# Second layer of a two-layer transformer: the experts' products by their weights go from VectorE to GpSimd

## The chip, the cores and the metric

The kernel runs on one core of a Trainium2 chip. The metric is the device time of one execution in microseconds. The engines are TensorE (PE: matmuls; PEld is its weight load), VectorE (DVE), ScalarE (ACT), GpSimd (POOL) and SyncE (SP, which issues DMAs). Each runs its own instructions in order, and they wait for each other by semaphores. TensorE writes to PSUM, VectorE and ScalarE read PSUM and SBUF, GpSimd works in SBUF.

## What is computed

Two layers on 32 x 256 tokens of 128 features, float32. The change is in the second. Cut to what matters:

```python
xn = _layernorm(x, axis=-1)
x = x + _L1_attn_ref(xn, ...) + _L1_ffn_ref(xn, ...)

def favor_features(data, proj):          # attention over 512 tokens, for q and k
    comb = einsum(dn, proj) - norm_sq
    comb = comb - jnp.max(comb, axis=-1, keepdims=True)
    return jnp.exp(comb) / math.sqrt(m) + EPS

for j in range(C):                       # feed-forward: C = 2 cycles, E = 6 experts, NS = 2 shared
    weights = softmax(where(sel, gate, -inf))        # sel: the top 2 of 6
    h = einsum('nh,ehi->eni', xf, exp_Wup) + exp_bup
    h = silu(einsum('eni,eij->enj', h, exp_Wg) + exp_bg) * h
    eo = einsum('eni,eih->enh', h, exp_Wdown) + exp_bdown
    combined = einsum('ne,enh->nh', weights, eo)     # weights also go in ahead of exp_Wdown
    ...                                              # + two shared experts, residual, RMS norm
```

## The kernel before, in words

The second layer (`second_block`) handles 16 groups of 512 tokens (4 tiles of 128). A group passes through two cycles of the feed-forward block. One group in one cycle is a run: 32 runs, numbered `b`. They are ordered so that two groups alternate: a loop iteration holds four runs, group A cycle 0, group B cycle 0, A cycle 1, B cycle 1. The attention features of half a group are worked out beside each run.

A run has eight slots `k`, one for each of 2 shared and 6 routed experts (steps x = 0 to 7, experts from x = 2 on). `over_runs` writes the slots out for every engine; each engine's `slot(k, prev, run, nxt, far)` gives its own work in its own order. The loop's body starts at slot 5.

One step passes through the engines like this. TensorE does `gate(x)` and `up(x)` in slot x (three matmuls each, L134 to L136). ScalarE does the tanh (L1798) and h (L1793). VectorE, in slot x + 1, does `silu(x)`: L1641 (gate from PSUM plus bias, times h), L1651 (tanh plus 1, times that), and for an expert L1656, the product by `wide_w`, the expert's weights spread over the partitions. The result `h2` goes to TensorE's `down_step(x)` (L2009, eight instructions), which stands in slot x + 2 behind `gate` and ahead of `up` and of the slot's other matmuls. For a shared expert L1647 takes the place of L1651 and L1656. I write down(x), h2(x), L1641(x) for the instruction of step x.

TensorE's other matmuls by slot, behind `up`: slot 0 the transposes of the attended values (L1977), slot 2 the projection, slot 4 the transposes of the next run's input (L1901), slot 5 keys and values (L1955, L1939) and the product for keys and queries (L1914), slot 6 router logits (L1906). In slots 0, 1, 2 and 4 a `comb` (L1923) follows for a feature.

VectorE by slot, behind `silu`: slot 0 `normalise` (L1708 to L1712, reads L1977's result), slot 1 `gather` (L1661, reads the sum of the down steps) and, for a new group, `moments` (L1728, L1732); slot 3 `finish` (L1721), `rms_norm` (four L1668) and, for a new group, `norm` (four L1737); slot 5 `values` (L1692) and `lower_rows` (L1686, reads ScalarE's L1828, which reads L1914); slot 6 the mask and `logits` (L1608). In slots 0, 1, 2 and 4 `feature` follows (maximum L1676, then subtraction L1678, both from PSUM). The `router` (L1620 to L1628) stands at the head of slot 7 and `routed` (L1633, L1635) at the head of slot 0, each ahead of `silu`.

GpSimd: in slot 5 `halve` (L1451, L1453) for the next run; for a new group `place_of` and `fetch` (L1460, L1467: rows gathered by indirect DMA) in slots 5 and 6, then `add_rows` (L1475, L1479) in slot 0 and `inverse_std` (L1443, L1445) in slot 2; the RMS factors (L1506, L1508) in slot 2; L1512 in slot 4 and L1517 in slot 7, two wide additions for the result. Nothing is fetched in two of four runs.

SyncE loads `wide_w` (three buffers for six experts), each load behind the `h2` of the expert three steps earlier, and moves the rows for the features.

`carry_wait` adds one to a semaphore `passed`, an instruction of its own behind a wait. Waits in the loop compare with a value worked out in registers.

## Time and profile before

| | |
|---|---|
| median of 3 runs | 2208.49 us (2202.17 to 2211.93) |
| profiled execution | 2197.03 us, its span 2194.9 us |
| instructions | 45538 |
| second layer | from about 975 us of the span to its end |

The page's second part, in 40 slices of 55 us, shows the layers:

```profile
PE   7123999999999995958988879889889889798897
DVE  6675888888888873438998988989989989989997
ACT  3000555555555552416655656656556556556565
POOL 3002344444444441031221230321312211302210
PEclk9985999999999997979999999999999999999999
```

A digit is the busy share of a slice in tenths. From the 19th slice on it is the second layer. PEclk is the clock granted to TensorE, in tenths of full speed.

In the timeline a row gives start, duration (from the first start to the last end of a merged group), engine, line, operation, what is written and read, the count, and in brackets the idle time of the engine just before and what ended it. VectorE's instructions overlap a little: the next may start some 0.08 us before the end of one that it doesn't depend on.

### The profile page before, as it was taken

What the parts mean: (1) busy time and instruction counts of PE and PEld (TensorE: products, weight loads), DVE (VectorE), ACT (ScalarE), POOL (GpSimd) and SP (SyncE); (2) the same over time, 40 slices, a digit from 0 to 9 for tenths busy, and PEclk for the clock granted to TensorE, in tenths of its full rate; (3) what the DMA queues carried; (4) which work ended last, traced back from release to release, by engine and by line L of the source; (5) the groups of instructions that cost most, each with busy time, mean ns of one, the idle gap of its engine ahead of it and who ended that gap; (6) DMA issues with size and microseconds to landing.
All of it is one profiled execution on the core that took longest, in us unless ns stands there. A gap on an engine that the chain in (4) does not pass through costs nothing.

```text
span 2194.9 us, 45538 instructions
## 1 busy us (share of the span) xinstructions
PE 1817.9 (83%) x12976; PEld 1351.3 (62%) x12976; DVE 1797.9 (82%) x3794; ACT 1138.9 (52%) x1822; POOL 592.0 (27%) x835
## 2 busy tenths in 40 slices
PE   7123999999999995958988879889889889798897
PEld 7111555555566554746766767667667667676675
DVE  6675888888888873438998988989989989989997
ACT  3000555555555552416655656656556556556565
POOL 3002344444444441031221230321312211302210
PEclk9985999999999997979999999999999999999999
DMA  6002333333333313622322322232323223232322
GB/s 247 14 0 66 106 106 105 102 99 103 101 107 103 108 47 105 185 68 82 95 78 83 88 74 87 85 96 76 99 74 97 78 69 91 80 91 78 102 78 68
DMA packets 162675, 198.58 MB, mean 90 GB/s; under 512 B 18704, under 2 KB 105712, under 8 KB 162272
## 3 DMA queue, kind: packets, MB, share of 16 engines
q1 hardware_dynamic: 158368, 188.17, 28.7%
q0 software_dynamic: 4160, 8.53, 1.4%
q8 instruction: 83, 1.36, 0.3%
q14 instruction: 64, 0.52, 0.1%
HBM read 125.15 MB, written 54.53 MB: 82 GB/s over the span
## 4 chain that ended last, share of the span: by engine, by line
DVE 25%; PE 18%; issue 9%; ACT 2%; DVEq 1%; DMA 1%; POOL 1%; SPq 0%; POOLq 0%; ACTq 0%
DVE s_gh L1641 6%; PE s_ps_d L2009 6%; DVE s_gh L1651 4%; DVE s_fmax L1676 3%; DVE s_h L1656 2%; PE s_ps_c L1923 1%; DVE s_cur L1737 1%; PE s_ps_u L134 1%; PE s_ps_u L136 1%; PE s_ps_u L135 1%; DVE s_cur L1668 1%; DVE s_above L1622 1%; PE s_ps_n L1955 1%; PE s_ps_c L1914 1%; ACT s_h L1793 1%
## 5 line engine op out<-in xcount | busy, mean ns | idle before, releaser
L813 DVE TENSOR_REDUCE a_mx<-a_ps_a 128x2 f32<-128x512 f32 x512 | 328.2, 681 | 73.5 <-PE a_ps_a L975 69.7
L909 ACT ACTIVATE a_ex<-a_ps_s 128x1024 f32<-128x1024 f32 x256 | 261.8, 1023 | 184.8 <-PE a_ps_s L996 181.8
L2009 PEld LDWEIGHTS s_ps_d<-pack,s_h 128*128 128x128 f32 x2048 | 266.0, 198 | 100.8 <-DVE s_h L1656 54.0
L2009 PE MATMUL s_ps_d<-pack,s_h 128*128 128x128 f32 x2048 | 295.9, 289 | 33.7 <-DVE s_h L1656 17.8
L1793 ACT ACTIVATE s_h<-s_ps_u,s_half_ub 128x512 f32<-128x512 f32 x256 | 176.2, 688 | 206.5 <-PE s_ps_u L136 206.5
L1798 ACT ACTIVATE s_th<-s_ps_g,s_half_b 128x512 f32<-128x512 f32 x256 | 174.3, 681 | 121.7 <-PE s_ps_g L136 73.1
L975 PE MATMUL a_ps_a<-a_kz,a_qs 128*128 128x512 f32 x512 | 186.9, 430 | 23.0 <-DMA a_kz<-a_ks 12.6
L1641 DVE SCALAR_TENSOR_TENSOR s_gh<-s_ps_g,s_gate_b,s_h 128x512 f32<-128x512 f32 x256 | 190.4, 744 | 13.1 <-issue 11.7
L996 PE MATMUL a_ps_s<-a_qm,a_kz 128*128 128x256 f32 x1024 | 191.1, 308 | 0.0
L134 PE MATMUL s_ps_g<-s_x_hi,s_gate_hi 128*128 128x512 f32 x256 | 124.3, 486 | 52.9 <-DVE s_gh L1641 30.8
L1011 PE MATMUL a_ps_o<-a_ex,a_vs 128*32 128x256 f32 x2048 | 163.6, 391 | 3.5 <-ACT a_ex L909 1.3
L1676 DVE TENSOR_REDUCE s_fmax<-s_ps_c 128x16 f32<-128x1024 f32 x128 | 155.3, 1213 | 6.4 <-PE s_ps_c L1923 6.3
L1678 DVE TENSOR_TENSOR s_feat<-s_ps_c,s_fmax 128x1024 f32<-128x1024 f32 x128 | 156.7, 1224 | 4.4
L996 PEld LDWEIGHTS a_ps_s<-a_qm,a_kz 128*128 128x128 f32 x1024 | 142.4, 189 | 18.7 <-issue 15.7
L1656 DVE TENSOR_TENSOR s_h<-s_gh,s_wide_w 128x512 f32<-128x512 f32 x192 | 132.9, 692 | 17.1 <-DVE s_gh L1651 12.7
L1804 ACT ACTIVATE s_feat<-s_feat 128x1024 f32<-128x1024 f32 x128 | 134.6, 1051 | 17.0 <-DVE s_feat L1678 17.0
L1506 POOL TENSOR_SCALAR s_msq<-s_msq 128x4 f32<-128x4 f32 x32 | 6.2, 194 | 505.8 <-ACT s_sq L1870 505.8
L1651 DVE SCALAR_TENSOR_TENSOR s_gh<-s_th,s_gh 128x512 f32<-128x512 f32 x192 | 136.8, 712 | 6.6
L134 PE MATMUL s_ps_u<-s_x_hi,s_up_hi 128*128 128x512 f32 x256 | 127.2, 497 | 0.0
L1923 PE MATMUL s_ps_c<-s_stack_p,s_rows 128*128 128x256 f32 x512 | 95.1, 309 | 37.9 <-DVE s_feat L1678 30.0
L975 PEld LDWEIGHTS a_ps_a<-a_kz,a_qs 128*128 128x128 f32 x512 | 89.4, 192 | 56.4 <-ACT a_full L903 19.0
L1923 PEld LDWEIGHTS s_ps_c<-s_stack_p,s_rows 128*128 128x128 f32 x512 | 70.2, 193 | 57.1 <-DVE s_feat L1678 45.5
(325 smaller groups left out, 3902.9 us busy)
## 6 DMA issues: line engine op xcount, KB each, us to landing
s_wide_w<-wide_dram SPq DMA_DIRECT2D x192, 256.0 KB, 3.4
s_rows<-kq_dram SPq DMA_DIRECT2D x96, 256.0 KB, 4.1
stack<-a_halves SPq DMA_DIRECT2D x64, 256.0 KB, 2.0
a_kz<-a_ks SPq DMA_DIRECT2D x256, 64.0 KB, 2.1
a_ks<-stack SPq DMA_DIRECT2D x96, 128.0 KB, 2.7
a_qs<-stack SPq DMA_DIRECT2D x96, 128.0 KB, 2.6
kq_dram<-s_kq_hi SPq DMA_DIRECT2D x32, 256.0 KB, 3.4
kq_dram<-s_kq_lo SPq DMA_DIRECT2D x32, 256.0 KB, 3.5
```

The costliest lines, as they stand in the source:

```text
L134: pe.matmul(out, lh, rh, start=start, stop=False)
L813: dve.tensor_reduce(mx[:, r.par, t, 4 * g + 2 * jp:4 * g + 2 * jp + 2], ps_a[place % 2][:, :].rearrange("p (h k) -> p h k", h=2), AX.X, AL ...
L909: act.activation(ex[:, u % 2], ps_s[u % 2][:, :].rearrange("p (j q) -> p j q", j=4), ACT.Exp).then_inc(exped, 1)
L975: pe.matmul(ps[:, :], qs[:, r.par, g, t * P:(t + 1) * P], kz[:, r.par, g, 2 * jp:2 * jp + 2, :], start=True, stop=True).then_inc(rows_made, 1)
L996: last = pe.matmul(ps_s[u % 2][:, j * SEQ:(j + 1) * SEQ], kz[:, b.par, g, j, kt * P:(kt + 1) * P], qm[:, g, :], start=True, stop=True)
L1641: dve.scalar_tensor_tensor(gh[:, x % 2], ps_g[x % 2][:, :], gate_b[:, x:x + 1], h[:, x % 2], ALU.add, ALU.mult).then_inc(gh_ready, 1)
L1651: dve.scalar_tensor_tensor(gh[:, x % 2], th[:, x % 2], 1.0, gh[:, x % 2], ALU.add, ALU.mult).then_inc(full_ready, 1)
L1656: dve.tensor_tensor(h2[:, x % 2], gh[:, x % 2], wide_w[:, e % WIDE, :], ALU.mult).then_inc(h2_ready, 1)
L1676: dve.tensor_reduce(fmax[:, i % 2, :], ps, AX.X, ALU.max).then_inc(f_own, 1)
L1793: act.activation(h[:, x % 2], ps_u[:, :], ACT.Identity, bias=half_ub[:, x:x + 1], scale=0.5).then_inc(h_ready, 1)
L1923: last = pe.matmul(ps_c[:, 4 * M * g:4 * M * g + 4 * M], rows[:, g, kq, tiles(t)], stack_p[:, :], start=True, stop=True)
L2009: last = pe.matmul(ps_d[:, tiles(t)], h2[:, x % 2, tiles(t)], step(x)[4], start=x == 0 and t == 0, stop=x == STEPS - 1 and t == GROUP - 1, ...
```

## The change

The product by `wide_w` leaves VectorE's `silu` and becomes `weigh` on GpSimd, at the head of the slot in which VectorE does `silu` of the same step. It waits for L1651 (`full_ready`), for the `h2` of the step before, for `wide_w`, and for the down step that last read its buffer; each wait is followed by `carry_wait`. VectorE's L1641 gets a wait for the `h2` of two steps before (its buffer `gh` is read by `weigh`), and the shared step one for the `h2` of the step before.

GpSimd's wide additions get a wait each (`beside_feature`) for the maximum of a feature: the product of `add_rows` for feature 0 in slot 0, its addition for feature 1 in slot 1, the addition L1512 for feature 3 in slot 4, and L1517, which moves from slot 7 to slot 1 of the following run, for feature 1. `moments` moves from slot 1 to slot 2. The norm becomes a `scalar_tensor_tensor` with rstd spread over 128 columns in place of a `tensor_scalar`.

```diff
+            def beside_feature(run, i):
+                pool.wait_ge(f_own, 4 * run.b + i + 1 + BASE)
+                carry_wait(core, pool)
+
+            def share_rows(r, run=None):
                 pool.wait_ge(y_in, 64 * r.group + 64)
                 carry_wait(core, pool)
-                pool.tensor_tensor(yr[:, :, :], yr[:, :, :], core.weight[:, rows].unsqueeze(2).broadcast_to([P, GROUP, P]),
+                if run:
+                    beside_feature(run, 0)
+                pool.tensor_tensor(yr[:, :, :], yr[:, :, :], core.weight[:, bass.ds(r.group * GROUP, GROUP)].unsqueeze(2).broadcast_to([P, GROUP, P]),
                                    ALU.mult).then_inc(share_ready, 1)
+            def add_rows(r, run=None):
+                rows_of = bass.ds(r.group * GROUP, GROUP)
                 pool.wait_ge(share_ready, r.group + 1 + BASE)
                 carry_wait(core, pool)
+                if run:
+                    beside_feature(run, 1)
+                pool.tensor_tensor(core.x[:, rows_of, :], core.x[:, rows_of, :], yr[:, :, :], ALU.add).then_inc(x_ready, 1)
+
+            def weigh(r, x):
+                e = x - NS
+                pool.wait_ge(full_ready, E1 * r.b + e + 1 + BASE)
+                carry_wait(core, pool)
+                pool.wait_ge(h2_ready, 8 * r.b + x + BASE)
+                carry_wait(core, pool)
+                pool.wait_ge(wide_in[e % WIDE], 32 * r.b + 16 + 16 * (e // WIDE) + BASE)
+                carry_wait(core, pool)
+                pool.wait_ge(down_made, 8 * r.b + x - 1 + BASE)
+                carry_wait(core, pool)
+                pool.tensor_tensor(h2[:, x % 2], gh[:, x % 2], wide_w[:, e % WIDE, :], ALU.mult).then_inc(h2_ready, 1)
...
             def slot(k, prev, run, nxt, far):
+                r, x = behind(k, 1, prev, run)
+                if r and x >= NS:
+                    weigh(r, x)
                 if far and far.cyc == 0:
...
                 if nxt and nxt.cyc == 0 and k == 0:
-                    add_rows(nxt)
+                    share_rows(nxt, run)
+                if nxt and nxt.cyc == 0 and k == 1:
+                    add_rows(nxt, run)
+                if k == 1 and prev and prev.cyc == 0:
+                    pool.wait_ge(written, 16 * prev.group - 16 + BASE)
+                    carry_wait(core, pool)
+                    beside_feature(run, 1)
+                    pool.tensor_tensor(res[:, prev.side], core.x[:, bass.ds(prev.group * GROUP, GROUP), :],
...
                 if k == 4 and prev and prev.cyc == 1:
...
+                    if run:
+                        beside_feature(run, 3)
...
-                if k == 7 and run.cyc == 0:
...
                 dve.wait_ge(h_ready, 8 * r.b + x + 1 + BASE)
+                dve.wait_ge(h2_ready, 8 * r.b + x - 1 + BASE)
                 dve.scalar_tensor_tensor(gh[:, x % 2], ps_g[x % 2][:, :], gate_b[:, x:x + 1], h[:, x % 2],
...
                     dve.wait_ge(down_made, 8 * r.b + x - 1 + BASE)
+                    dve.wait_ge(h2_ready, 8 * r.b + x + BASE)
...
-                dve.wait_ge(full_ready, E1 * r.b + e + 1 + BASE)
-                dve.wait_ge(wide_in[e % WIDE], 32 * r.b + 16 + 16 * (e // WIDE) + BASE)
-                dve.wait_ge(down_made, 8 * r.b + x - 1 + BASE)
-                dve.tensor_tensor(h2[:, x % 2], gh[:, x % 2], wide_w[:, e % WIDE, :], ALU.mult).then_inc(h2_ready, 1)
...
-                    dve.tensor_scalar(cur[:, r.side, 0, t, :], core.x[:, r.group * GROUP + t, :], mv[:, t, 0:1],
-                                      rstd[:, t:t + 1], ALU.subtract, ALU.mult).then_inc(xn_ready, 1)
+                    dve.scalar_tensor_tensor(cur[:, r.side, 0, t, :], core.x[:, r.group * GROUP + t, :], mv[:, t, 0:1],
+                                             rstd[:, t:t + 1].broadcast_to([P, P]), ALU.subtract, ALU.mult).then_inc(xn_ready, 1)
...
-                    if k == 1:
+                    if k == 2:
                         moments(nxt)
```

## Rows read from the trace of the kernel before

**Rows 1.** The page's first part: busy us, share of the span, instructions.
```profile
PE 1817.9 (83%) x12976; PEld 1351.3 (62%) x12976; DVE 1797.9 (82%) x3794; ACT 1138.9 (52%) x1822; POOL 592.0 (27%) x835
```

**Rows 2.** The page's groups: busy, mean ns | idle before, releaser.
```profile
L1656 DVE TENSOR_TENSOR s_h<-s_gh,s_wide_w 128x512 f32<-128x512 f32 x192 | 132.9, 692 | 17.1 <-DVE s_gh L1651 12.7
```

**Rows 3.** Timeline of VectorE, L1708 in three successive runs.
```profile
1518.29 0.25 DVE L1708 TENSOR_SCALAR s_den<-s_ps_m 128x16 f32<-128x16 f32 x2
...
1553.85 0.25 DVE L1708 TENSOR_SCALAR s_den<-s_ps_m 128x16 f32<-128x16 f32 x2
...
1593.86 0.26 DVE L1708 TENSOR_SCALAR s_den<-s_ps_m 128x16 f32<-128x16 f32 x2 [1.39 <-PE s_ps_m L1977]
```

**Rows 4.** Timeline of VectorE, the plain run from 1635.20 to 1668.84.
```profile
1635.20 0.25 DVE L1708 TENSOR_SCALAR s_den<-s_ps_m 128x16 f32<-128x16 f32 x2
...
1647.77 0.69 DVE L1651 SCALAR_TENSOR_TENSOR s_gh<-s_th,s_gh 128x512 f32<-128x512 f32 x1
1648.66 0.69 DVE L1656 TENSOR_TENSOR s_h<-s_gh,s_wide_w 128x512 f32<-128x512 f32 x1 [0.20 <-DVE s_gh L1651]
...
1649.61 1.13 DVE L1668 SCALAR_TENSOR_TENSOR s_cur<-s_acc,s_rms,pack 128x128 f32<-128x128 f32 x4
1650.66 0.74 DVE L1641 SCALAR_TENSOR_TENSOR s_gh<-s_ps_g,s_gate_b,s_h 128x512 f32<-128x512 f32 x1
1651.43 0.69 DVE L1651 SCALAR_TENSOR_TENSOR s_gh<-s_th,s_gh 128x512 f32<-128x512 f32 x1
...
1658.02 0.88 DVE L1686 SCALAR_TENSOR_TENSOR s_kq_lo<-s_ps_c,pack,s_kq_hi 128x256 fp32r<-128x256 f32 x2
...
1660.47 0.69 DVE L1656 TENSOR_TENSOR s_h<-s_gh,s_wide_w 128x512 f32<-128x512 f32 x1 [0.19 <-DVE s_gh L1651]
...
1664.99 0.69 DVE L1651 SCALAR_TENSOR_TENSOR s_gh<-s_th,s_gh 128x512 f32<-128x512 f32 x1
...
1668.84 0.25 DVE L1708 TENSOR_SCALAR s_den<-s_ps_m 128x16 f32<-128x16 f32 x2
```

**Rows 5.** View of line L2009: what ended idle time before it (us, times).
```profile
  DVE s_h L1656: 71.7, 137
```

**Rows 6.** Timeline of TensorE in the plain run.
```profile
1649.41 1.16 PE L2009 MATMUL s_ps_d<-pack,s_h 128*128 128x128 f32 x8
...
1652.91 1.16 PE L2009 MATMUL s_ps_d<-pack,s_h 128*128 128x128 f32 x8
...
1666.47 1.16 PE L2009 MATMUL s_ps_d<-pack,s_h 128*128 128x128 f32 x8 [0.49 <-DVE s_h L1656]
...
1668.16 0.60 PE L1977 MATMUL s_ps_m<-pack,s_ot 128*128 128x128 f32 x4
```

**Rows 7.** Timeline of GpSimd, 1572 to 1603.
```profile
1572.02 0.18 POOL L1460 COPY s_place<-slot 128x4 uint32 x1
...
1576.31 1.28 POOL L1453 TENSOR_TENSOR s_x_lo<-s_curt,s_x_hi 128x512 fp32r<-128x512 f32 x1
...
1583.04 1.04 POOL L1475 TENSOR_TENSOR s_yr<-s_yr,weight 128x512 f32<-128x512 f32 x1 [2.94 <-DMA s_yr<-slots_out,s_place]
1584.36 1.29 POOL L1479 TENSOR_TENSOR x<-x,s_yr 128x512 f32 x1 [0.28 <-POOL s_yr L1475]
1601.32 0.24 POOL L1443 TENSOR_SCALAR s_ve<-s_mv 128x4 f32<-128x4 f32 x1 [15.66 <-DVE s_mv L1732]
```

**Rows 8.** Timeline of VectorE beside GpSimd's L1479 and ahead of its L1443.
```profile
1584.38 1.44 DVE L1622 TENSOR_TENSOR s_above<-s_gb 128x144 f32<-128x144 f32 x1
...
1600.80 0.32 DVE L1732 BATCH_NORM_AGGREGATE s_mv<-s_stats 128x2 f32<-128x6 f32 x3 [0.20 <-issue]
```

**Rows 9.** Views of lines L1622, L1737: count: duration ns min/median/max, first and last start.
```profile
L1622 DVE TENSOR_TENSOR s_above<-s_gb x32: 299/301/1439, 983.8 to 2144.3; 128x144 f32<-128x144 f32 x32
...
L1737 DVE TENSOR_SCALAR s_cur<-x,s_mv,s_rstd x64: 332/339/1322, 975.5 to 2066.9; 128x128 f32 x56, 128x128 f32<-128x128 f32 x8
```

**Rows 10.** Timeline of TensorE at the end of the run before 1593.86.
```profile
1589.92 1.87 PE L2009 MATMUL s_ps_d<-pack,s_h 128*128 128x128 f32 x8 [0.49 <-DVE s_h L1656]
```

More of the change, by code:

```diff
@@ L1483, in head @@
                 fetch(r, range(GROUP))
+                share_rows(r)
                 add_rows(r)
@@ L1497, in slot @@
                 if nxt and nxt.cyc == 0 and k == 0:
-                    add_rows(nxt)
+                    share_rows(nxt, run)
[6 more added lines that the diff above has]
+                    pool.tensor_tensor(res[:, prev.side], core.x[:, bass.ds(prev.group * GROUP, GROUP), :],
+                                       field(core, "pb").unsqueeze(1).broadcast_to([P, GROUP, P]),
+                                       ALU.add).then_inc(res_ready, 1)
                 if k == 5 and nxt:
@@ L1511, in slot @@
                     pool.wait_ge(read[OUT], prev.b + 1 + BASE)
+                    if run:
+                        beside_feature(run, 3)
                     pool.tensor_tensor(res[:, prev.side], res[:, prev.side], cur[:, prev.side, CYCLES],
                                        ALU.add).then_inc(fin_done, 1)
-                if k == 7 and run.cyc == 0:
-                    pool.wait_ge(written, 16 * run.group - 16 + BASE)
-                    carry_wait(core, pool)
-                    pool.tensor_tensor(res[:, run.side], core.x[:, bass.ds(run.group * GROUP, GROUP), :],
-                                       field(core, "pb").unsqueeze(1).broadcast_to([P, GROUP, P]),
-                                       ALU.add).then_inc(res_ready, 1)
             over_runs(pool, head, slot)
```

3 lines of the change are left out of this document (removed).

## Prediction

> **What bounds the kernel now.** I read the page's busy shares first: VectorE 82% and TensorE 83% of the span [rows 1], so neither is the answer alone. The change touches the second layer only, which is 32 runs (a run is one group of 512 tokens through one cycle; L1656 runs 192 times for 6 experts [rows 2]). So I took that layer's timeline next and cut it where the same VectorE instruction returns. L1708 returns after 35.56, 40.01, 41.34 and 33.64 us (1518.29, 1553.85, 1593.86, 1635.20, 1668.84 [rows 3, 4]): a loop iteration of four runs takes 150.55 us. The last of these is plain (no moments, no row fetch, no loop branch), and I use it as the ruler.
>
> In the plain run VectorE has almost no gap. It falls into four stretches [rows 4]. I write L1651(x) for the second product of step x, and its end is its start plus 0.69.
> - A, end of L1651(6) 1665.68 to L1708 1668.84: 3.16.
> - B, L1708 1635.20 to the end of L1651(2) 1648.46: 13.26.
> - C, from there to L1686 1658.02: 9.56.
> - D, from there to the end of L1651(6) 1665.68: 7.66.
>
> The sum is 33.64. But TensorE is tied into the same stretches. It runs its slots in order, and in each the down projection of step x (L2009) stands ahead of `up` and of what VectorE reads next. The view of L2009 says what released it: L1656 in 137 of 192 experts' steps, 71.7 us of waiting [rows 5]. In TensorE's timeline of the plain run down(2) starts at 1649.41, 0.95 after the end of L1651(2); down(3) at 1652.91; down(6) at 1666.47 [rows 6]. In stretch A, L1977 is released by down(6) through program order, ends at 1668.76, and L1708 starts at 1668.84. So both paths through A end together: what makes h2 later there makes the run longer, and what frees VectorE gives nothing.
>
> **The change, part by part.**
>
> *Removed from VectorE:* 192 x L1656, 132.9 us busy and 17.1 us idle before it, 150.0 us at most, 4.7 a run [rows 2].
>
> *Added to GpSimd:* 192 products of two full 128x512 tiles. GpSimd's own rows: 1.04 for L1475, where one operand is a broadcast scalar, 1.28 for L1453 and 1.29 for L1479 with two full tiles [rows 7]. The new product is of the second kind: 1.28, bounds 1.04 and 1.29.
>
> The Trainium skill (GPSIMD Engine Reference, Elementwise side-by-side cycle accounting) gives 4497 ns for 2048 fp32 elements. A quarter of that, called an estimate, is 1.12; by it the three late products of a run that count below would come to 3 x 0.16 x 32 = 15 us less.
>
> *Hop.* L1656 followed L1651 on its own engine. The new product waits for a semaphore of VectorE, and four waits each followed by a `carry_wait` stand ahead of it, all behind the first. With one such wait GpSimd starts 0.20 after VectorE's result (1601.12 to 1601.32), and 0.28 after its own where an address is worked out too (1584.08 to 1584.36) [rows 7, 8]. Four: at least 0.28 if the later three are free, at most 0.28 + 3 x 0.20 = 0.88. I take 0.68, in the upper part, as none of the later three can begin before the first is through, though they need not wait themselves. h2 is then ready 0.68 + 1.28 = 1.96 after L1651's end; TensorE starts down 0.06 later (1649.35 to 1649.41), at 2.02. Now it is 0.79 to 0.95. Bounds for 2.02: 1.38 to 2.23.
>
> *Blocking.* L1622 takes 0.30 at the median and 1.44 at most [rows 9]; the long one (1584.38) lies under GpSimd's L1479 (1584.36 to 1585.65) [rows 7, 8]; one L1737 in four takes 1.32 against 0.34 [rows 9]. So a VectorE instruction with two SBUF inputs stands still while GpSimd reads SBUF. Those that read PSUM I saw nowhere lengthened (L1641 stays at 0.74 [rows 4]). Where the new product meets the first kind, VectorE loses up to 1.3.
>
> Now the stretches of the plain run:
> - A: down(6) at 2.02, then the 2.37 from 1666.47 to 1668.84 [rows 4, 6] that TensorE needs for down, up and the transposes: 4.39. Against 3.16: +1.23. VectorE's own saving vanishes in this wait. Bounds 3.75 to 4.60.
> - B: no expert product lies in it: 13.26.
> - C: after L1651(2) come L1721 and four L1668 with two SBUF inputs (1.05). L1641(3) starts at 2.20 now and would at 1.31 without the 0.89 of L1656(2) [rows 4]; but two L1668 pass, the product (0.68 to 1.96) stops the third, and two more of 0.26 follow it: 2.49. L1651(3) ends 1.46 later, at 3.95; h2(3) 1.96 after that; down(3) at 5.97. From down(3) to L1686 is 5.11 (1652.91 to 1658.02 [rows 4, 6]); it stands for down, `up`, four more groups of matmuls and ScalarE's copy, and I take it as having no slack, which is its upper bound. C = 11.08, +1.52. Without blocking TensorE sets it: 2.02 + 3.50 (down(2) to down(3)) + 5.11 = 10.63; with the cheapest hop 9.99.
> - D: 7.66 less the 0.88 that L1656(5) took (0.19 and 0.69 [rows 4]) is 6.78, then one block of the router's small instructions (L1620 to L1628) by the product of x=5, 1.0 to 1.3, and some 0.2 where L1453, now behind the product of x=4, meets L1651(5): 8.1, +0.45. Bounds 6.78 to 8.3.
>
> Plain run: 4.39 + 13.26 + 11.08 + 8.1 = 36.8, +3.2.
>
> *Queued behind the new waits on GpSimd:* in slot 5 `place_of`, two fetches and `halve` now stand behind the product of x=4, and x=5 behind all of them. From the place copy to the end of L1453 is 5.57 (1572.02 to 1577.59) [rows 7], of which 1.99 is `halve`. So in the two runs of four that fetch, h2(5) comes about 2.9 later than in the plain run; TensorE's down(5), up(7) and so L1641(7) wait for it, and the router is blocked twice. Part of this lies beside the router: I take 1.3, bounds 0 and 2.9. The fetched rows land in time as before, since `share_rows` waits for feature 0's maximum anyway. SP's loads of wide_w wait for h2 too, and are wanted three steps later: nothing.
>
> *Wide additions moved:* L1475's work goes behind feature 0's maximum, L1479's and L1517's behind feature 1's, L1512's behind feature 3's. Each then runs beside L1678, L1641 (both read PSUM), 2.0 us before the next instruction with two SBUF inputs, and takes 1.3 at most: nothing on the path. What they cost now goes: 35.56 - 33.64 = 1.9 in each fetching run (router), a further 1.4 in the 40.01 run (TensorE is late and slow at 1589.92 [rows 10], and L1708 at 1593.86 waits 1.39 for it [rows 3]), and 1.0 of what the four L1737 take (1.32 - 0.34 [rows 9]), twice of four. If the cover failed, 1.3 in half of the runs: 21 us.
>
> *Moments to slot 2, norm as a scalar_tensor_tensor:* the moments stay on VectorE's path in another slot, and the norm's form takes what L1668 of the same shape takes, 1.05 for four [rows 4], which is what four unblocked L1737 would (0.34 each, overlapping like those). Both at nothing.
>
> Runs after: plain 33.64 + 3.2 = 36.8; fetching 35.56 + 3.2 + 1.3 - 1.9 = 38.2; fetching with moments and norm 40.01 + 3.2 + 1.3 - 1.9 - 1.4 - 1.0 = 40.2; the one with moments, norm and the loop branch 41.34 + 3.2 - 1.0 = 43.5. Sum 158.7 against 150.55: +8.2 per iteration, and 31 full periods are 7.75 of them: **+64 us**. The profiled execution took 2197 (span 2194.9), so 2261 by its own time. The median of the three runs, 2208.5, is 0.5% above it. I forecast 2265, between 2261 and that plus the 11 us by which the median stands higher.
>
> **Rivals.**
> 1. *The freed VectorE wins (faster).* Place: stretches A and C. Price of the hop at its lower bound (1.38) and no blocking by the products: plain run 3.75 + 13.26 + 9.99 + 6.78 = 33.8, no gain at all, but the old blocks go: fetching 35.56 + 0.1 - 1.9 (-1.8), with moments and norm -4.2, loop run -0.9. With +0.1 that is -6.8 per iteration, -53 us: 2144. For: the collisions of today are real, and 82% busy VectorE is relieved of 150 us. Against: TensorE waited for L1656 in 137 of 192 steps [rows 5], and four carried waits at 0.28 are the least that I can argue. It turns faster where the hop is below about 1.7. Chance 0.2.
> 2. *The two cancel (within 0.5%).* A hop near 1.7 with one block a run rather than three: 2197 to 2208. Chance 0.1.
> 3. *TensorE's clock falls besides.* It would idle 0.49 + 1.23 = 1.7 us before down(6) in every run, where it idles 0.49 [rows 6]. At 1589.92, behind the router's blocks, eight L2009 take 1.87 where they take 1.16 [rows 6, 10]: the lower of its two clocks, and L1708 then waits 1.39. Once more in each of 24 further runs: +33, 2298. Against: in the plain run the clock is up though TensorE waits in it several times. Chance 0.1.
>
> The Trainium skill (TensorE: Matmul & The Clock Gate, HAM oscillation) says that a wait that returns in each stage can throttle the array anew in each stage; by that rule rival 3 is what happens; the trace shows it behind a blocked router and not in the plain run.
>
> **How the numbers follow.** The forecast has 0.6, the rivals 0.2, 0.1 and 0.1. What a measurement can tell from no change is 0.5%, 11 us. Faster 0.2 (rival 1), same 0.1 (rival 2), slower 0.7. Range: down to rival 1's, rounded to 2150, up past rival 3's 2300 to 2310 for a hop of 2.23.
>
> **What would show it.** Right: VectorE's busy time falls by some 100 us, yet the plain run is above 36; L1708 and L1686 show waits of 1 us and more for L1977 and for L1828; L2009 waits for GpSimd's product in nearly all expert steps; one L1668 of four and one router instruction take about 1.3 more; GpSimd's product starts 0.5 to 0.9 after L1651 ends; h2(5) is latest in fetching runs. Wrong: if the product starts within 0.3, or TensorE's down steps are not the last thing that L1708 and L1686 wait for, or L1668 keeps 0.34, the time is nearer to 2150 to 2200.

## Result and the profile after

The changed kernel takes 2243.08 us (median of four runs, 2241.82 to 2247.58) against 2205.33 us of the kernel before on the same chip (four runs, 2199.51 to 2211.93). The ratio is 1.0175, 95% interval 1.0145 to 1.0204: slower, by 38 us. The profiled execution took 2247.58 us, its span 2245.7, 50.8 more than before's span.

The page's first part, and its row of the clock granted to TensorE in 40 slices:

```profile
PE 1834.4 (82%) x12976; PEld 1356.6 (60%) x12976; DVE 1725.9 (77%) x3602; ACT 1143.9 (51%) x1822; POOL 834.3 (37%) x1027
...
PEclk9999999999999989969999999999999999999998
```

VectorE is 72 us less busy than in [rows 1], not the 133 us that left it: 61 us came back, as instructions that take longer. GpSimd took on 242 us. The groups of the page show the new producer and its consumer:

```profile
L2041 PE MATMUL s_ps_d<-pack,s_h 128*128 128x128 f32 x2048 | 300.8, 292 | 131.9 <-POOL s_h L1504 115.8
L1504 POOL TENSOR_TENSOR s_h<-s_gh,s_wide_w 128x512 f32<-128x512 f32 x192 | 248.2, 1292 | 414.6 <-DVE s_gh L1687 397.3
```

L1504 is the product on GpSimd (L1656 before), L2041 the down projection (L2009 before), L1687 the second product of `silu` (L1651 before). The product takes 1.29 where VectorE took 0.69 [rows 2].

The view of L2041, what ended its idle time (us, times; weight loads and matmuls counted together), and the view of the waits from 1000 to 2240 us (us in total, times, longest):

```profile
  POOL s_h L1504: 289.6, 238
```

```profile
PEld s_ps_d L2041 <- POOL s_h L1504: 173.8, 137, 3.0
...
PE s_ps_d L2041 <- POOL s_h L1504: 115.8, 101, 2.5
...
DVE s_den L1740 <- PE s_ps_m L2009: 54.3, 32, 3.5
...
DVE s_kq_lo L1718 <- ACT s_kq_hi L1860: 32.8, 31, 1.1
```

The wait of TensorE for `h2` was 71.7 us [rows 5] and is 289.6 us. Both figures, and their counts of 137 and 238, add weight loads and matmuls. In the views of waits the weight loads alone waited 54.0 us in 96 places before, and 173.8 in 137 now; the matmuls 17.8 in 41, and 115.8 in 101. It passes on: VectorE waits for the transposes in all 32 runs, 54.3 us (L1740), where it waited in 8, 10.0 us (L1708). VectorE lost work and gained waits.

I cut the plain run in the same way as before. Timeline of VectorE from L1740 to the next L1740:

```profile
1504.97 0.26 DVE L1740 TENSOR_SCALAR s_den<-s_ps_m 128x16 f32<-128x16 f32 x2 [1.84 <-PE s_ps_m L2009]
...
1517.46 0.69 DVE L1687 SCALAR_TENSOR_TENSOR s_gh<-s_th,s_gh 128x512 f32<-128x512 f32 x1
...
1518.40 2.15 DVE L1700 SCALAR_TENSOR_TENSOR s_cur<-s_acc,s_rms,pack 128x128 f32<-128x128 f32 x4
1520.48 0.74 DVE L1676 SCALAR_TENSOR_TENSOR s_gh<-s_ps_g,s_gate_b,s_h 128x512 f32<-128x512 f32 x1
...
1528.92 0.88 DVE L1718 SCALAR_TENSOR_TENSOR s_kq_lo<-s_ps_c,pack,s_kq_hi 128x256 fp32r<-128x256 f32 x2 [1.07 <-ACT s_kq_hi L1860]
...
1531.86 1.25 DVE L1654 TENSOR_TENSOR s_gb<-s_g,pack 128x24 f32<-128x24 f32 x1
...
1536.32 0.69 DVE L1687 SCALAR_TENSOR_TENSOR s_gh<-s_th,s_gh 128x512 f32<-128x512 f32 x1
...
1538.14 1.22 DVE L1687 SCALAR_TENSOR_TENSOR s_gh<-s_th,s_gh 128x512 f32<-128x512 f32 x1
...
1541.18 0.26 DVE L1740 TENSOR_SCALAR s_den<-s_ps_m 128x16 f32<-128x16 f32 x2 [1.83 <-PE s_ps_m L2009]
```

Beside it GpSimd, steps 2, 5 and 6, and TensorE, down(2), down(3), down(6) and the transposes:

```profile
1518.82 1.32 POOL L1504 TENSOR_TENSOR s_h<-s_gh,s_wide_w 128x512 f32<-128x512 f32 x1 [1.50 <-DVE s_gh L1687]
...
1531.78 1.28 POOL L1504 TENSOR_TENSOR s_h<-s_gh,s_wide_w 128x512 f32<-128x512 f32 x1 [1.17 <-DVE s_gh L1687]
1537.54 1.26 POOL L1504 TENSOR_TENSOR s_h<-s_gh,s_wide_w 128x512 f32<-128x512 f32 x1 [4.48 <-DVE s_gh L1687]
```

```profile
1520.19 1.16 PE L2041 MATMUL s_ps_d<-pack,s_h 128*128 128x128 f32 x8 [1.05 <-POOL s_h L1504]
...
1523.81 1.16 PE L2041 MATMUL s_ps_d<-pack,s_h 128*128 128x128 f32 x8
...
1538.86 1.16 PE L2041 MATMUL s_ps_d<-pack,s_h 128*128 128x128 f32 x8 [1.55 <-POOL s_h L1504]
...
1540.55 0.60 PE L2009 MATMUL s_ps_m<-pack,s_ot 128*128 128x128 f32 x4
```

One chain is to be read across the three. L1687(6) ends at 1537.01, the product starts 0.53 later, ends at 1538.80, down(6) starts at 1538.86, the transposes end at 1541.15, and L1740 starts at 1541.18, having waited 1.83. That is stretch A, 4.17. B is 13.18 (1504.97 to 1518.15), C 10.77 (to 1528.92), D 8.09 (to 1537.01), together 36.21.

And three instructions stand still under a GpSimd product: one of the four L1700 (2.15 for the four, the product from 1518.82 to 1520.14; before 1.13 [rows 4]), L1654 under step 5's, and L1687(7) under step 6's.

The 31 periods between the 32 first L1740 of a run last 1197.6 us (1033.5 to 2231.1), before 1155.1 (1026.5 to 2181.6): +42.5. A further 7.0 lies ahead of the first and 1.3 behind the last.

### The profile page after: what moved, and what is told of

It is laid out like the page before. It is cut to its first block, busy times and chain, and to the rows that moved or that the text cites. A ratio compares the mean times of both kernels' runs of the same rounds, so it can differ in the third digit from the quotient of the medians.

```text
span 2245.7 us, 46575 instructions
## 1 busy us (share of the span) xinstructions
PE 1834.4 (82%) x12976; PEld 1356.6 (60%) x12976; DVE 1725.9 (77%) x3602; ACT 1143.9 (51%) x1822; POOL 834.3 (37%) x1027
## 3 DMA queue, kind: packets, MB, share of 16 engines
q8 instruction: 79, 1.29, 0.3%
## 4 chain that ended last, share of the span: by engine, by line
PE 20%; DVE 18%; issue 10%; POOL 5%; ACT 2%; DVEq 1%; POOLq 1%; DMA 1%; ACTq 0%; SPq 0%
PE s_ps_d L2041 7%; DVE s_gh L1676 5%; POOL s_h L1504 4%; DVE s_fmax L1708 3%; DVE s_gh L1687 2%; PE s_ps_u L134 2%; PE s_ps_u L136 2%; PE s_ps_u L135 2%; DVE s_cur L1700 1%; PE s_ps_c L1955 1%; PE s_ps_n L1987 1%; ACT s_h L1825 1%; PE s_ps_c L1946 1%; DVE s_acc L1693 1%; PE s_ps_g L134 1%
## 5 line engine op out<-in xcount | busy, mean ns | idle before, releaser
L2041 PE MATMUL s_ps_d<-pack,s_h 128*128 128x128 f32 x2048 | 300.8, 292 | 131.9 <-POOL s_h L1504 115.8
L1504 POOL TENSOR_TENSOR s_h<-s_gh,s_wide_w 128x512 f32<-128x512 f32 x192 | 248.2, 1292 | 414.6 <-DVE s_gh L1687 397.3
L2041 PEld LDWEIGHTS s_ps_d<-pack,s_h 128*128 128x128 f32 x2048 | 264.8, 199 | 213.7 <-POOL s_h L1504 173.8
L1676 DVE SCALAR_TENSOR_TENSOR s_gh<-s_ps_g,s_gate_b,s_h 128x512 f32<-128x512 f32 x256 | 190.5, 744 | 16.3 <-issue 6.4
L1708 DVE TENSOR_REDUCE s_fmax<-s_ps_c 128x16 f32<-128x1024 f32 x128 | 155.7, 1216 | 27.9 <-PE s_ps_c L1955 27.7
L1687 DVE SCALAR_TENSOR_TENSOR s_gh<-s_th,s_gh 128x512 f32<-128x512 f32 x192 | 145.3, 757 | 6.6
L136 PE MATMUL s_ps_u<-s_x_lo,s_up_hi 128*128 128x512 f32 x256 | 105.6, 413 | 0.0
L135 PE MATMUL s_ps_u<-s_x_hi,s_up_lo 128*128 128x512 f32 x256 | 105.0, 410 | 0.0
```

What stands on the lines that cost most here:

```text
L1504: pool.tensor_tensor(h2[:, x % 2], gh[:, x % 2], wide_w[:, e % WIDE, :], ALU.mult).then_inc(h2_ready, 1)
L1676: dve.scalar_tensor_tensor(gh[:, x % 2], ps_g[x % 2][:, :], gate_b[:, x:x + 1], h[:, x % 2], ALU.add, ALU.mult).then_inc(gh_ready, 1)
L1687: dve.scalar_tensor_tensor(gh[:, x % 2], th[:, x % 2], 1.0, gh[:, x % 2], ALU.add, ALU.mult).then_inc(full_ready, 1)
L1708: dve.tensor_reduce(fmax[:, i % 2, :], ps, AX.X, ALU.max).then_inc(f_own, 1)
L2041: last = pe.matmul(ps_d[:, tiles(t)], h2[:, x % 2, tiles(t)], step(x)[4], start=x == 0 and t == 0, stop=x == STEPS - 1 and t == GROUP - 1, ...
```

## Experiments

Each ratio below is to the kernel before on the same chip, and its 95% interval stands in brackets. The experiments ran on several chips, on which the kernel before took 2199.5 to 2205.3 us, so medians from different chips compare only to some 5 us; the ratios take that out. So that the kernels can be laid side by side, this table gives the medians over the 31 periods of each profiled execution, cut at the same instructions. P, F, G and L are the plain run, the fetching run, the fetching run with moments and norm, and the one with moments, norm and the loop branch; A, C and D are the stretches of P (B is 13.2 to 13.4 everywhere); the clock is the granted one from 1100 to 2080 us in the view of windows, as a share of 2.4 GHz.

| kernel | median us | A | C | D | P | F | G | L | clock |
|---|---|---|---|---|---|---|---|---|---|
| before | 2205.3 | 3.15 | 9.56 | 7.66 | 33.63 | 35.55 | 40.07 | 41.59 | 0.97 |
| after | 2243.1 | 4.18 | 10.77 | 8.09 | 36.23 | 38.13 | 39.81 | 41.92 | 0.96 |
| e1_rest_only | 2154.4 | 3.15 | 9.56 | 7.66 | 33.63 | 33.67 | 37.52 | 40.33 | 0.99 |
| e2_product_only | 2241.7 | 4.2 | 10.78 | 8.08 | 36.22 | 37.10 | 39.64 | 41.77 | 0.98 |
| e3_wait_last | 2194.1 | 3.73 | 10.21 | 7.56 | 34.68 | 36.44 | 38.53 | 40.65 | 0.99 |
| e4_no_product | 2100.9 | 2.76 | 9.27 | 6.94 | 32.43 | 32.43 | 34.36 | 38.87 | 0.98 |
| e5_only_x6 | 2202.4 | 4.32 | 9.59 | 7.73 | 34.82 | 35.50 | 38.37 | 42.78 | 0.97 |
| e6_only_x7 | 2151.9 | 3.11 | 9.58 | 7.72 | 33.60 | 33.60 | 37.10 | 40.07 | 0.98 |
| e7_blocking_only | 2241.4 | 4.05 | 10.06 | 8.51 | 35.90 | 37.62 | 39.76 | 43.01 | 0.95 |
| e8_fetch_later | 2232.7 | 4.17 | 10.77 | 8.09 | 36.20 | 36.89 | 38.44 | 41.29 | 0.97 |
| e9_late_only | 2198.8 | 4.15 | 10.28 | 7.41 | 35.04 | 36.63 | 38.16 | 40.39 | 0.97 |
| e10_norm_as_before | 2151.8 | 3.15 | 9.56 | 7.66 | 33.62 | 33.66 | 37.49 | 40.04 | 0.98 |
| e11_wait_last_fetch_later | 2177.8 | 3.72 | 10.22 | 7.56 | 34.68 | 34.77 | 37.19 | 41.68 | 0.99 |

The medians of F and L hide two levels. The same kind of run is longer where the granted clock falls to 1.2 GHz in it. Two fetching runs of the changed kernel, in the view of windows (length, busy time of the engines, then the granted clock, third from the end):

```profile
1541.18:1579.30 38.12, 33.51 (x238) 26.54 (x237) 31.14 (x52) 22.92 (x41) 15.19 (x15) 0.96 0.29 84
1696.49:1733.57 37.08, 32.23 (x238) 25.48 (x237) 31.29 (x52) 22.92 (x41) 15.28 (x16) 1.00 0.32 86
```

The clock fell in seven of its eight fetching runs, and in two of its eight plain runs (37.83 at 1814.83 against 36.22). In e2 below it fell in four fetching and three plain ones. Where a kind of run is seen both ways in one kernel, the fall costs 0.7 (e7's P, 36.58 against 35.89) to 1.7 us (e8's F, 37.82 against 36.12). The kernel before has falls too (its G is at 0.96 in six of eight, e1's never), so what they make up of the 38 us was not isolated.

### The two halves of the change

**e1_rest_only** keeps the moved additions, moments and norm, and leaves the product on VectorE.

```diff
-                r, x = behind(k, 1, prev, run)      # GpSimd
-                if r and x >= NS:
-                    weigh(r, x)
...
+                dve.tensor_tensor(h2[:, x % 2], gh[:, x % 2], wide_w[:, e % WIDE, :], ALU.mult).then_inc(h2_ready, 1)
```

> The product stays on VectorE as in the kernel before; only the rest of the change is done (wide additions beside a feature's maximum, moments in slot 2, the norm's other form). My theory: the change is two opposite things, and this part is the gain. It takes away the blocks of the router (1.9 us in each fetching run), of the norm (1.0 us in two runs of four) and the late, slow TensorE behind them (1.4 us in one): 7.2 us of a loop iteration of 150.8, so about 52 to 56 us: 2150 to 2155, and the plain run stays at 33.6. Rival (the rearrangement is neutral or costs as much as it saves, the loss of the changed kernel lies in it): 2195 or more.

**e2_product_only** is the other half: the kernel before with `weigh` on GpSimd. Cut, against the changed kernel:

```diff
-                    share_rows(nxt, run)
-                if nxt and nxt.cyc == 0 and k == 1:
-                    add_rows(nxt, run)
+                    add_rows(nxt)                   # slot 0, no wait for a feature
...
-                    if k == 2:
+                    if k == 1:
                         moments(nxt)
```

> Only the product goes to GpSimd; wide additions, moments and norm stay as in the kernel before. My theory: the late h2 alone lengthens the plain run from 33.6 to 36.2 as in the changed kernel, the old blocks stay, and the fetching runs lose more: some 95 to 110 us over the kernel before, 2295 to 2315. Rival (the loss comes from the added waits and the moved additions): 2240 or less.

e1: 2154.37 us, ratio 0.9777 [0.9746, 0.9808], as expected. The fetching run falls from 35.55 to the plain run's 33.67. e2: 2241.71 us, ratio 1.0168 [1.0136, 1.02]; I had expected 2295 to 2315. This is a miss and the most useful number of the study, and it lies only 2 us above the bound that I had given the rival (the loss comes from the added waits and the moved additions, 2240 or less); that rival is out by e1, which has the moved additions and gains. The rest of the change is worth 49 us while the product is on VectorE and nothing once it is on GpSimd (2241.7 without it, 2243.1 with it). Where the clock stays up, e2 and the changed kernel are alike run by run: 36.21 and 36.22 for P, 36.99 and 37.09 for F, 39.64 and 39.66 for G.

The trace shows why. GpSimd works in order, and `weigh` stands at the head of each slot, so the additions come later without any `beside_feature`. Timelines of e2, GpSimd and VectorE:

```profile
1505.82 1.54 POOL L1533 TENSOR_TENSOR s_res<-x,pack 128x512 f32<-128x512 f32 x1
...
1583.92 1.28 POOL L1479 TENSOR_TENSOR x<-x,s_yr 128x512 f32 x1 [0.27 <-POOL s_yr L1475]
```

```profile
1582.54 1.21 DVE L1690 TENSOR_REDUCE s_fmax<-s_ps_c 128x16 f32<-128x1024 f32 x1
1583.78 1.22 DVE L1692 TENSOR_TENSOR s_feat<-s_ps_c,s_fmax 128x1024 f32<-128x1024 f32 x1
```

In the kernel before L1479 lay beside the router at the end of a fetching run [rows 7, 8]. In e2 it stands behind product(7) and starts 2.47 us into the next run (its L1722 is at 1581.45), beside instructions that read PSUM and keep their length. L1512 (e2's L1528) moved in the same way, from 16.9 to 21.0 us into its run, about where it is in the changed kernel (21.1), and the norm, in its old form, is no longer blocked. The view of e2's L1751 (count: ns min/median/max), to be held against L1737 in [rows 9]:

```profile
L1751 DVE TENSOR_SCALAR s_cur<-x,s_mv,s_rstd x64: 330/334/347, 979.4 to 2105.7; 128x128 f32 x56, 128x128 f32<-128x128 f32 x8
```

The fourth addition, L1533 (1505.82 to 1507.36), lies mostly in the 1.84 us up to 1508.25 that VectorE waits ahead of its L1722. Product(7) starts only at 1507.33, but down(7) stands behind the transposes on TensorE.

### Is it the lateness of h2, or the blocking?

**e4_no_product** leaves the product by the experts' weights out of the computation altogether: L1687's instruction writes h2. It gives the relief of VectorE with neither cost.

```diff
-                if r and x >= NS:
-                    weigh(r, x)
...
-                dve.scalar_tensor_tensor(gh[:, x % 2], th[:, x % 2], 1.0, gh[:, x % 2],
-                                         ALU.add, ALU.mult).then_inc(full_ready, 1)
...
+                dve.scalar_tensor_tensor(h2[:, x % 2], th[:, x % 2], 1.0, gh[:, x % 2],
+                                         ALU.add, ALU.mult).then_inc(h2_ready, 1)
```

> The changed kernel with the product by the weights left out altogether (the expert's L1687 writes h2 itself; the weights are still spread and loaded, and GpSimd does nothing in its place), so it computes another function. It shows what VectorE's 150 us are worth when h2 isn't late and nothing is blocked. My theory: TensorE's path then bounds stretches A (0.06 + 2.37 = 2.4) and C (about 8.7), D is 6.8, B 13.2: plain run 31.1, and with the gains of the rest about 2150 - 78 = 2070. Rival (VectorE's work alone bounds the layer): its 4.7 us a run go in full, plain run 28.9, 2000 to 2010.

2100.94 us, 0.9528 [0.9497, 0.9558]; expected 2070, a miss: A, C and D are all longer than I had worked out (2.76, 9.27, 6.94). Taking 4.7 us of VectorE's work out of each run shortens the plain run by only 1.2 (33.63 to 32.43), though h2 even comes earlier. An offload without any price could have won about 53 us over e1.

**e9_late_only** also leaves that product out, but puts in its place, behind the same four waits, a GpSimd memset as long as the product, which only then announces h2. It has the lateness without GpSimd reading SBUF.

```diff
-                pool.tensor_tensor(h2[:, x % 2], gh[:, x % 2], wide_w[:, e % WIDE, :], ALU.mult).then_inc(h2_ready, 1)
+                pool.memset(spare[:, :], 0.0).then_inc(h2_ready, 1)      # spare is 128x1408
...
-                dve.scalar_tensor_tensor(gh[:, x % 2], th[:, x % 2], 1.0, gh[:, x % 2],
+                dve.scalar_tensor_tensor(h2[:, x % 2], th[:, x % 2], 1.0, gh[:, x % 2],
```

> The changed kernel with the product left out: the expert's L1687 writes h2 itself, and GpSimd, behind the same four waits, only clears a spare tile of 128x1408 (about 1.27 us, it reads nothing) and then tells TensorE that h2 is there. It computes another function. It has the lateness and the relief; whether it blocks VectorE depends on whether a GpSimd instruction that only writes does. My theory (only reading blocks): A stays at 4.2, C falls from 10.8 to about 10.4 and D from 8.1 to 6.9, plain run 34.7 and not 36.2, about 2196. Rival (any GpSimd instruction blocks): the changed kernel's 2243 within 8 us. Against e4_no_product (2101) the difference is the price of the lateness alone.

**e7_blocking_only** is e1 (product on VectorE, h2 in time) with an additional GpSimd product of constants into a spare tile at the same places: blocking without lateness.

```diff
+                pool.wait_ge(full_ready, E1 * r.b + e + 1 + BASE)
...
+                pool.tensor_tensor(spare[:, 0:N], field(core, "up")[:, 0:N], field(core, "gw")[:, 0:N], ALU.mult).then_inc(set_pool, 1)
```

> The kernel of e1_rest_only with VectorE's product kept, and beside it on GpSimd, behind four waits at the same place, a product of two constant 128x512 tiles into a spare tile, which nobody waits for. It has the blocking without the lateness and without the relief. My theory: VectorE's instructions with two SBUF inputs stand still under it, about 1.0 in A (L1635's counterpart), 1.0 in C (one L1668 of four), 0.7 to 1.2 in D (the router): about 3 us a run, 2240 to 2255. Rival (only the lateness of h2 matters, blocking is hidden in slack): 2154 to 2170.

e9: 2198.82 us, 0.9987 [0.9969, 1.0005], as expected. e7: 2241.42 us, 1.0188 [1.0161, 1.0215], as expected. The memset does not block L1702. Timelines of e9, VectorE and GpSimd:

```profile
1493.52 1.13 DVE L1702 SCALAR_TENSOR_TENSOR s_cur<-s_acc,s_rms,pack 128x128 f32<-128x128 f32 x4
```

```profile
1493.91 1.27 POOL L1505 MEMSET s_spare<- 128x1408 f32 x1 [1.48 <-DVE s_h L1689]
```

And the view of e9's L1702 beside the view of after's L1700 (count: ns min/median/max), the same instruction:

```profile
L1702 DVE SCALAR_TENSOR_TENSOR s_cur<-s_acc,s_rms,pack x128: 341/347/352, 1042.4 to 2190.1; 128x128 f32<-128x128 f32 x128
```

```profile
L1700 DVE SCALAR_TENSOR_TENSOR s_cur<-s_acc,s_rms,pack x128: 337/345/1383, 1046.9 to 2238.5; 128x128 f32<-128x128 f32 x128
```

But e9 is not quite without blocking, and D is 7.41 where I had expected 6.9. `halve` (L1454), which reads SBUF, now stands behind a memset and in the plain run meets VectorE's L1689, otherwise 0.69. Timelines of e9, VectorE and GpSimd:

```profile
1505.11 1.04 DVE L1689 SCALAR_TENSOR_TENSOR s_h<-s_th,s_gh 128x512 f32<-128x512 f32 x1
```

```profile
1504.32 1.29 POOL L1454 TENSOR_TENSOR s_x_lo<-s_curt,s_x_hi 128x512 fp32r<-128x512 f32 x1
```

In e7 the same four instructions as e9's L1702 (L1703), beside a product of constants that read SBUF, take 1.63. Timelines of e7, VectorE and GpSimd:

```profile
1515.27 1.63 DVE L1703 SCALAR_TENSOR_TENSOR s_cur<-s_acc,s_rms,pack 128x128 f32<-128x128 f32 x4
```

```profile
1514.66 1.31 POOL L1505 TENSOR_TENSOR s_spare<-pack 128x512 f32<-128x512 f32 x1 [1.46 <-DVE s_gh L1686]
```

At most 352 ns beside a writing GpSimd, up to 1383 beside a reading one. The Trainium skill (SBUF — State Buffer, Who interferes with whom) has it that a VectorE instruction with two SBUF inputs contends with a GpSimd instruction that reads SBUF and not with one that only writes it, that the shared pair of ports is an exclusive lock, and that the order of issue decides who blocks; by that rule the memset should cost L1702 nothing and the product of e7 up to its own length per meeting, and both rows agree.

The account in medians, each step with its run: e1 to e4, relief of VectorE, -53; e4 to e9, h2 later, +98 (in the plain run some 0.35 of it is `halve` on L1689); e9 to after, GpSimd reads rather than writes, +44. Sum +89, which is after less e1. By the ratios, free of the chip, the steps are -55, +101 and +41. In the plain run, at the upper clock throughout, they are -1.2, +2.6 and +1.2. Blocking with h2 in time costs 87 us (e7 less e1). That is not the price of the blocking in the changed kernel: in e7 VectorE still makes its own products, and other instructions meet GpSimd's, such as L1668 (1.07 at 1533.35, 0.18 otherwise). It shows that blocking alone can cost that much.

### Which step's product counts?

**e5_only_x6** and **e6_only_x7** put only one step's product on GpSimd, over e1.

```diff
-                if r and x >= NS:
+                if r and x in (6,):          # e6: (7,)
                     weigh(r, x)
```

> The kernel of e1_rest_only (2154 us, plain run 33.6) with one product of six, that of step 6, on GpSimd. My theory (a late h2 that TensorE waits for lengthens the run, what VectorE saves is worth nothing there): stretch A goes from 3.15 to 4.18 as in the changed kernel, the others stay, 31 x 1.03 = 32 us more: 2186. Rival (what VectorE is freed of comes off the run): 32 x 0.72 = 23 us less, 2131.

> As e5_only_x6, but the one product on GpSimd is that of step 7, whose h2 TensorE takes only 0.86 us after it is ready in the kernel of e1_rest_only (2154). My theory (where h2 has slack the move is free, but VectorE's 0.72 goes into its wait for TensorE's transposes, which end together with it): 2150 to 2162. Rival (VectorE's relief comes off the run): 23 us less, 2131. Rival (any product on GpSimd costs about as much as that of step 6 did, 48 us): 2200.

e5: 2202.44 us, 1.0004 [0.9988, 1.0019], 48 us above e1 rather than the expected 32. Stretch A is 4.32, C and D are as in e1. Timelines of e5, VectorE, GpSimd and TensorE:

```profile
1516.09 0.69 DVE L1687 SCALAR_TENSOR_TENSOR s_gh<-s_th,s_gh 128x512 f32<-128x512 f32 x1
...
1521.10 0.26 DVE L1747 TENSOR_SCALAR s_den<-s_ps_m 128x16 f32<-128x16 f32 x2 [1.11 <-PE s_ps_m L2016]
```

```profile
1517.46 1.26 POOL L1504 TENSOR_TENSOR s_h<-s_gh,s_wide_w 128x512 f32<-128x512 f32 x1 [11.11 <-DVE s_gh L1687]
```

```profile
1518.77 1.16 PE L2048 MATMUL s_ps_d<-pack,s_h 128*128 128x128 f32 x8 [1.70 <-POOL s_h L1504]
```

One product of 1.26, 0.68 behind its input, makes TensorE wait 1.70 and VectorE 1.11. A's 1.17 in 31 periods is 36 us. The rest goes with the granted clock, 0.97 against 0.99 in e1: three fetching runs at the full clock take 34.81 like the plain run, four with a fall in them 36.2 to 36.4 (0.95 or 0.96). L is 42.78 against 40.33; how much of that is the clock was not isolated. e6: 2151.94 us, 0.9782 [0.9754, 0.9809], as expected: down(7) stands behind the transposes that L1740 waits for, and its product may be on either engine. So, of the two steps tried, the one is dear whose product stands just ahead of a matmul that the next stage waits for, and the other is free.

### The length of the hand-over

**e3_wait_last** is the changed kernel with its waits in another order: those that are long satisfied first, L1687's result last, without a `carry_wait` behind it.

```diff
-                pool.wait_ge(full_ready, E1 * r.b + e + 1 + BASE)
-                carry_wait(core, pool)
                 pool.wait_ge(h2_ready, 8 * r.b + x + BASE)
...
+                pool.wait_ge(full_ready, E1 * r.b + e + 1 + BASE)
                 pool.tensor_tensor(h2[:, x % 2], ...
```

> The changed kernel with GpSimd's wait for VectorE's L1687 put last of the four and without its carried add, so that the other three are already passed when it is released. My theory: the hop of 0.53 to 0.67 us falls to 0.1 to 0.2 and each late edge (one in stretch A, two in C) by 0.4: plain run 36.2 to about 35.1, some 30 to 35 us, 2208 to 2213. Rival (VectorE's blocked instructions set the time, not the lateness of h2): the time stays within 10 us of the changed kernel's 2243.

2194.05 us, 0.9954 [0.9942, 0.9966]; expected 2208 to 2213, so it gained more than I had worked out: 49 us by moving one wait and dropping its carry. Timelines of e3, VectorE and GpSimd:

```profile
1496.94 0.69 DVE L1686 SCALAR_TENSOR_TENSOR s_gh<-s_th,s_gh 128x512 f32<-128x512 f32 x1
```

```profile
1497.71 1.28 POOL L1503 TENSOR_TENSOR s_h<-s_gh,s_wide_w 128x512 f32<-128x512 f32 x1 [0.91 <-DVE s_gh L1686]
```

The product starts 0.08 after its input's end (1497.63 to 1497.71), where it took 0.53 to 0.67. The three carried waits and the late one's own carry had cost 0.45 to 0.6 us in each hand-over. A, C and D fall by 0.45, 0.56 and 0.53, 1.5 a plain run; as much in each of 31 periods would be 48 us. I had expected D to gain nothing. The clock is better too, 0.99 against 0.96.

### GpSimd's queue in the fetching runs

Timelines of the changed kernel in a fetching run, GpSimd and then TensorE's down(5):

```profile
1564.81 0.19 POOL L1460 COPY s_place<-slot 128x4 uint32 x1
1565.83 1.09 POOL L1467 DMA_INDIRECT s_yr<-slots_out,s_place  x1 [0.83 <-POOL s_place L1460]
1567.23 1.07 POOL L1467 DMA_INDIRECT s_yr<-slots_out,s_place  x1 [0.30 <-issue]
...
1569.01 1.43 POOL L1453 TENSOR_TENSOR s_x_lo<-s_curt,s_x_hi 128x512 fp32r<-128x512 f32 x1
1570.40 1.48 POOL L1504 TENSOR_TENSOR s_h<-s_gh,s_wide_w 128x512 f32<-128x512 f32 x1
```

```profile
1571.93 1.79 PE L2041 MATMUL s_ps_d<-pack,s_h 128*128 128x128 f32 x8 [2.51 <-POOL s_h L1504]
```

Its input, L1687(5), was there at 1567.47; h2(5) is ready at 1571.88, 4.41 later. TensorE waited 2.51 and its eight matmuls take 1.79 where they take 1.16 at the upper clock.

**e8_fetch_later** moves the two pairs of fetches from slots 5 and 6 to 6 and 7, behind the products; **e11_wait_last_fetch_later** is that together with e3's order.

```diff
                 if far and far.cyc == 0:
-                    if k == 5:
-                        place_of(far)
-                        fetch(far, (0, 1))
                     if k == 6:
+                        fetch(far, (0, 1))
+                    if k == 7:
                         fetch(far, (2, 3))
...
+                if k == 5 and far and far.cyc == 0:
+                    place_of(far)
```

> The changed kernel with the fetches one slot later: slot 5 has the product, halve and the copy of the places, the two pairs of indirect DMAs go to slots 6 and 7. My theory: in the fetching runs h2(5) comes 4.4 and 3.1 us after L1687 because GpSimd has 5.6 us of work queued ahead of it; with the fetches behind the product it comes at 1.9, these runs lose 1.9 and 0.6 us, and TensorE's clock falls there no more: 20 to 35 us less than 2243, 2208 to 2223. Rival (the queue isn't what delays them, or the rows now land too late for the addition): 2240 or more.

> e3_wait_last (2194) and e8_fetch_later (10 to 19 us less than the changed kernel) together: the best of the product on GpSimd. My theory: the two act on different things and add up, 2172 to 2185, still slower than e1_rest_only's 2154, as h2 is 0.6 later than on VectorE and blocking remains. Rival (without the lateness the relief pays): 2154 or less.

e8: 2232.73 us, 1.0152 [1.0114, 1.019], a miss: 10 us below after's median where I expected 20 or more, and by the ratios only 5, which is not clear of their intervals. In the profiled executions it is 19. F falls by 1.24 and G by 1.37 in the medians. Where the clock stays up, F is 36.12 (at 1840.44) against 37.09 in the changed kernel, so the queue is worth 0.97 there; the clock still falls in four of e8's eight fetching runs (37.5 to 37.8), which I had expected it to do no more. e11: 2177.82 us, 0.9908 [0.9875, 0.9941], as expected; its F (34.77) is as long as its P (34.68), and the clock falls in neither. With both mendings the whole change beats the kernel before by 0.9%, and is still 26 us behind e10 on the same chip, which doesn't move the product.

### The norm's form

**e10_norm_as_before** is e1 with the norm as a `tensor_scalar`.

```diff
-                    dve.scalar_tensor_tensor(cur[:, r.side, 0, t, :], core.x[:, r.group * GROUP + t, :], mv[:, t, 0:1],
-                                             rstd[:, t:t + 1].broadcast_to([P, P]), ALU.subtract, ALU.mult).then_inc(xn_ready, 1)
+                    dve.tensor_scalar(cur[:, r.side, 0, t, :], core.x[:, r.group * GROUP + t, :], mv[:, t, 0:1],
+                                      rstd[:, t:t + 1], ALU.subtract, ALU.mult).then_inc(xn_ready, 1)
```

> The kernel of e1_rest_only with the norm as the tensor_scalar that it was. Its 64 instructions take 0.34 us in either form when nothing blocks them, and no wide addition lies beside them any more. My theory: no difference, 2154 within 4 us. Rival (the older form is the one that collides with GpSimd): 2160 or more.

2151.8 us, 0.9785 [0.9756, 0.9815]: no difference from e1. The view of e10's L1768, the norm in its old form (count: ns min/median/max):

```profile
L1768 DVE TENSOR_SCALAR s_cur<-x,s_mv,s_rstd x64: 334/340/346, 977.3 to 2018.3; 128x128 f32 x56, 128x128 f32<-128x128 f32 x8
```

With the additions moved the old form is at most 346 ns. The 1322 ns of [rows 9] came from where the GpSimd addition stood, not from the form; e2's L1751 says the same.

## Why the prediction was right, and where it was off

The forecast was 2265, slower; it is 2243, slower, inside a wide range (2150 to 2310). The mechanism of the plain run held. The sum was too large by 22 us, and it came that near partly by luck, as errors of opposite sign met in it.

- **What ties the runs together** (both paths through A end together, freeing VectorE gives nothing): shown. e4 takes the whole product from VectorE and wins only 1.2 of 4.7 a plain run, with h2 earlier besides; e6 frees VectorE of one product of 0.69 with down(6) in time, and the plain run stays (33.60 for 33.63); L1740 in the changed kernel waits 1.83 for the transposes.
- **A misreading.** "TensorE waited for L1656 in 137 of 192 steps": the view adds 96 weight loads and 41 matmuls, so it was at most 96 of 192. The conclusion stands on stretch A, where both paths end together. My sign of being right, a wait for GpSimd's product in nearly all expert steps, came in 137 of 192 (the weight loads).
- **Hop 0.68, down at 2.02.** Measured 0.67 for step 2, with down(2) at 2.04 (1518.15 to 1520.19), but 0.53 for steps 3, 4, 6 and 7 (0.59 for step 5), with down(6) at 1.85. This term was mis-sized by 0.15: A is 4.18 rather than 4.39. C is 10.77 rather than 11.08 because down(3) starts at 5.66 rather than 5.97; half of that is the hop, half that the blocked L1700 delay L1676(3) only to 2.33, not 2.49. From down(3) to L1718 it is 5.11 in both kernels: no slack, as taken.
- **Product 1.28, lower bound 1.04.** Median 1.28 (mean 1.29). The estimate from the Trainium skill's figure (GPSIMD Engine Reference, Elementwise — side-by-side cycle accounting), 1.12, is not what these rows show. The price can be above my bound: it was 1.48 at 1570.40, where VectorE's L1657 (1569.35 to 1570.75) was under way.
- **Blocking.** One L1700 in four and one router instruction in the plain run, as said; D is 8.09 for 8.1, though the 0.2 that I gave to L1453 isn't in it (L1687(5) takes 0.69 at 1530.50). L1687, with two SBUF inputs as well, was not in my list: L1687(7) takes 1.22 under product(6) in each plain run. Its delay ends within L1740's wait of 1.83.
- **The plain run**, 36.8 forecast, 36.23 measured.
- **Fetching runs.** h2(5) was to come 2.9 later than in the plain run; it comes 2.5 later (4.41 against 1.88). The total, 38.2, was met by 38.13, but by luck: at the upper clock the run takes 37.09, 0.87 above the plain run, and the other 1.0 is the clock, which no term of my sum held; it made up for the product, over-estimated by 0.6, and the queue, by 0.4.
- **What the moved additions cost now goes.** It goes, but not because they were moved. By my terms the product would add 4 x 3.2 + 2 x 1.3 = 15.4 an iteration and the rest take off 1.9 + 4.3 + 1.0 = 7.2. The rest alone takes off 5.7 (e1: F -1.88, G -2.55, L -1.26), and the product over that adds 10.9 (after less e1: P +2.60, F +4.46, G +2.29, L +1.59). Both terms were too large, and they partly cancel, in G above all (4.5 for 2.29, and 4.3 for 2.55). The product over the kernel before adds only 3.9 (e2: P +2.59, F +1.55, G -0.43, L +0.18), as GpSimd's queue behind `weigh` moves the additions by itself. I had read the old blocks as something that only `beside_feature` removes, and never asked where they land in a queue with the product in it.
- **Loop run**, 43.5 forecast, 41.92 measured: 1.6 of the 2.6 by which an iteration was over-estimated, the largest error in the total of a run. I had carried the plain run's +3.2 over whole. At the branch TensorE shows 2.7 us of "issue" ahead of its gate matmul (1641.09), which may cover C's lateness; no run isolates that.
- **Sum.** Iteration 156.1 (36.23 + 38.13 + 39.81 + 41.92) against 158.7 forecast, and 150.8 before: +5.3, times 7.75 is +41, against +64.
- **Rivals.** Rival 1 needed a hop without a price; e3 shows that a hop of 0.08 exists, and that even then VectorE's relief doesn't win (2194, not 2144), since the product's own length remains. Rival 2 is near what e3 measures, by another way. Rival 3 is true in part: of eight plain runs the clock falls in two, of eight fetching runs in seven, and from 1100 to 2080 us it is 0.96 against 0.99 in e1. The Trainium skill's rule on waits that return in each stage (TensorE: Matmul & The Clock Gate, HAM oscillation), whose example has longer waits than these, thus came true in some of the runs, not in each: the eight matmuls take 1.16 behind a wait of 1.55 (1538.86) and 1.79 behind one of 2.51 (1571.93). The same wait in the same place is followed by either level (e2's fetching runs keep it four times in eight), and what decides between them stays open.

The fastest version with the whole computation is the change without its headline: e1, or e10 and e6 beside it, 2.2% faster than the kernel before.
